# Fixed first blocks for every expert list, and expert weights spread over routing and the first blocks

## The chip, the cores and the metric

One Trainium2 chip, 8 cores, one program on all of them, each with its own 4096 of the 32768 tokens. The metric is the time of the slowest core in microseconds (us).

## The reference

```python
# x: (16, 2048, 1024), 8 experts of 1024 x 1024, top 2
def ffn(x):                       # x: layer-normed rows
    logits = x @ gate_w.T
    w, sel = jax.lax.top_k(logits, 2)
    w = softmax(w, axis=1)
    expert_out = einsum('nc,edc->ned', x, expert_w)
    return sum over the two chosen experts of w * expert_out

x = x + 0.5 * ffn(layernorm(x))
x = x + attn(layernorm(x))        # q, k: exp(-square/2) of projections; coeff = sum(q*k) per head; (coeff*v) @ Wo + bo
x = x + 0.5 * ffn(layernorm(x))
```

## The kernel before

Each core works through three parts. In the first, 32 tiles of 128 tokens are normed, transposed and gated; the normed rows go to DRAM, and GpSimd writes each token's number with an indirect DMA into the list of each of its two experts (routing). From the lists' lengths a table is made that says, for each of 71 blocks of 128 list entries, which expert it is of; GpSimd gathers a block's rows, TensorE multiplies them with that expert's 1024 x 1024 weights out of Wexp, and the product is scattered. The attention part follows, in which half of Wexp (experts 4 to 7) is lent to other buffers and restored afterwards from a bf16 copy in DRAM. The last part is the second routed layer, whose 78 blocks add into x_out.

The expert weights are f32 in DRAM and are cast by GpSimd's DMAs, in 64 portions (8 for each expert): 32 are issued ahead of all routing and 32 behind its first groups of tiles. TensorE waits for all 64 before the first block, and in the last part for the whole restored half.

Of the kernel before, what the change touches and what calls it, by code (L numbers as in the profile page):

```python
# [17 lines left out]
NT = 32  # L18
D = 1024
# [11 lines left out]

NROOM = [NE, 2 * (NE + 1)]
EW = 8
# [6 lines left out]
NYS = 4  # L40
NYO = [NYS, 6]
GA = 2
GB = 2
# [5 lines left out]
def build_program():  # L49
# [6 lines left out]
    c_bf = nc.dram_tensor("c_bf", [128, 832], F32, kind="ExternalInput")  # L56
    c_f32 = nc.dram_tensor("c_f32", [128, 72], F32, kind="ExternalInput")
    c_ids = nc.dram_tensor("c_ids", [128, 2 * NT * EW], I32, kind="ExternalInput")
# [19 lines left out]
    CB = sb("CB", [128, 832], BF16)  # L78
    CF = sb("CF", [128, 72], F32)
    IDS = sb("IDS", [128, 2 * NT * EW], I32)  # L80
# [26 lines left out]
    IDSW = IDS[:, :].bitcast(F32).rearrange("p (g k w) -> p g k w", k=2, w=EW)  # L107
    FARB = YB[0][:, 0:512].bitcast(I32)

# [13 lines left out]
    WG = CB[:, 512:576]  # L123
    IOTA8 = CF[:, 0:8]

    LISTAT = [CF[:, 8:16], CF[:, 48:64]]
    PB = [CF[:, 16:17], CF[:, 64:65]]
    PL = CF[:, 65:66]
    PASS = [CB[:, 576 + i * 128:576 + (i + 1) * 128] for i in range(2)]
# [20 lines left out]
    exp_saved = sem("exp_saved")  # L150
    exp_back = sem("exp_back")
    NBACK = 8 + 8 + 8
    qk_in = sem("qk_in")
# [49 lines left out]
    def uses(count, n, i):  # L203
        return len(range(i, count, n))
# [9 lines left out]
    def _(pe):  # L214
# [52 lines left out]
        def experts(f):  # L267
            def rows_transposed(b):
                pe.wait_ge(gathered[f][b % NXG[f]], 16 * (b // NXG[f] + 1))
                if b >= 2:  # L270
                    pe.wait_ge(rows_t[f], b - 1)
                transposes(XG[b % NXG[f]], T16[b % 2]).then_inc(rows_tr[f], 1)

            rows_transposed(0)
            for b in range(NB[f]):
                if b + 1 < NB[f]:
                    rows_transposed(b + 1)
                row = pe.alloc_register(f"expert{f}_{b}")
                pe.reg_load(row, ETAB[0:1, b:b + 1])
                at = pe.snap(row, donate=True, min_val=0, max_val=(NE - 1) * D)  # L280
                addresses = []
                pe.wait_ge(rows_t[f], b + 1)
                if b >= 2:
                    pe.wait_ge(y_lo[f], b - 1)
                    pe.wait_ge(y_hi[f], b - 1)
                at_h = [at, at + 512]
                for c in range(NCH):
                    for h in range(2):
                        ins = pe.matmul(bank[2 + 2 * (b % 2) + h][:, :], XT[b % 2][:, c * 128:(c + 1) * 128],  # L289
                                        Wexp[c][:, bass.ds(at_h[h], 512)],  # L290
                                        start=(c == 0), stop=(c == NCH - 1))
                        addresses.append(bass.RegisterHandle(ins.ins.ins[0].regref, pe.engine))
                for register in addresses + [pe.lower_val(v) for v in (at_h[0] * 2, at_h[1] * 2, at_h[1])] + [row]:
                    pe.free_register(register)
                ins.then_inc(y_mm[f], 1)
# [15 lines left out]
        tables(0)  # L311
        for e in range(NE):
            pe.wait_ge(exp_in[e], 16 * NCH)
        experts(0)
# [100 lines left out]
        tables(1)  # L415
        pe.wait_ge(exp_back, 16 * NBACK)
        experts(1)
# [3 lines left out]
    def _(ve):  # L421
# [79 lines left out]
        def tables(f):  # L501
# [6 lines left out]
            ve.drain()  # L508
            ve.tensor_copy(TBL[:, 0:8], TBI[:, 8:16])
            ve.drain()  # L510
# [6 lines left out]
            passed = TBL[:, 32:40]  # L517
            ve.tensor_scalar(passed, sums, PB[f], None, ALU.is_le)
            ve.drain()
# [3 lines left out]
            ve.tensor_reduce(TBL[:, 49:50], TBL[:, 40:48], AX.X, ALU.add)  # L523
            ve.tensor_scalar(EBB[:, :], TBL[:, 48:49], float(NE - 1), None, ALU.min)
            ve.scalar_tensor_tensor(TBL[:, 50:51], TBL[:, 48:49], float(CAP // 128), PB[f], ALU.mult, ALU.add)
            if f == 1:
                ve.drain()
                ve.tensor_tensor(TBL[:, 50:51], TBL[:, 50:51], PL, ALU.add)
            ve.memset(IDT[:, :], FAR)
            ve.tensor_copy(IDF32, ID)  # L530
# [10 lines left out]
            ve.drain()  # L541
            ve.tensor_scalar(IDXG[f], IDXS[:, 0:NB[f]], 1, None, ALU.logical_shift_right).then_inc(idx_done[f], 1)
            if f == 1:
                ve.wait_ge(w_tr, 1)
# [20 lines left out]
        for i in range(2):  # L565
            ve.memset(RS[i][:, :], 0.0)
        ve.memset(FARB, FAR).then_inc(far_set, 1)
        ve.wait_ge(cf_in, 16)
# [11 lines left out]
        ve.tensor_copy(RT[:, 0:NE], RS[0][:, :]).then_inc(sums_done[0], 1)  # L580
        ve.wait_ge(list_clear[0], 16 * NROOM[0])
        ve.wait_ge(list_clear[1], 16 * NROOM[1])
        for i in range(NYB):
            ins = ve.memset(YB[i][:, :], 0.0)
        ins.then_inc(rows_clear, 1)
        tables(0)
# [243 lines left out]
    def _(gp):  # L830
# [13 lines left out]
        def experts(f):  # L844
# [4 lines left out]
                                  bounds_check=last_list_block[f], oob_is_err=False).then_inc(ids_got[f], 16)  # L849
            gp.wait_ge(idx_done[f], 1)  # L850
            for i in range(NYS if f == 0 else 2):
                i = i if f == 0 else i + 2
                gp.wait_ge(xh_stored[f][i], 16 * (uses(NT, NYS, i) if f == 0 else uses(NT, 2, i - 2)))

            def gather(b):
# [7 lines left out]
            def scatter(b):  # L863
                gp.wait_ge(y_lo[f], b + 1)
                gp.wait_ge(y_hi[f], b + 1)
                if f == 1:
# [4 lines left out]
                    if b == NBP:  # L871
                        for i in range(NYO[1]):
# [7 lines left out]
                                      oob_is_err=False).then_inc(scattered[0][b % NYS], 16)  # L880

            for b in range(NXG[f]):
                gather(b)
            for b in range(NB[f]):
                if b >= 1 and b + NXG[f] - 1 < NB[f]:
                    gather(b + NXG[f] - 1)
                if f == 0 and b < 64:
                    attention_weights(b)
                scatter(b)
# [9 lines left out]

        def load_expert(e):  # L900
            for c in range(NCH):
                gp.dma_start(Wexp[c][:, e * D:(e + 1) * D], w_exp[e, :, c * D:(c + 1) * D]).then_inc(exp_in[e], 16)

        gp.dma_start(CB[:, :], c_bf[:, :]).then_inc(cb_in, 16)
        for e in range(4):
            load_expert(e)
        gp.wait_ge(ids_in, 16)
        gp.wait_ge(list_clear[0], 16 * NROOM[0])
        for g in range(NT // GA):
            list_rows(0, g, GA)  # L910
            if g % 2 == 1 and g < 8:
                gp.wait_ge(exp_in[g // 2], 16 * NCH)
                load_expert(4 + g // 2)
        gp.wait_ge(rows_clear, 1)
# [7 lines left out]
        gp.wait_ge(bo_in, 16)  # L922
        gp.wait_ge(list_clear[1], 16 * NROOM[1])
        for t in (0, 1):
# [13 lines left out]
    def _(sy):  # L938
# [8 lines left out]
        def clear_list(f):  # L947
            rows = lists[f][:, :].rearrange("(q p a) o -> q p (a o)", p=128, a=256 // EW)
            for q in range(NROOM[f]):
                sy.dma_start(rows[q, :, :], FARB).then_inc(list_clear[f], 16)  # L950

# [6 lines left out]
        clear_list(0)  # L958
        clear_list(1)
        for t in range(NT):  # L960
# [5 lines left out]

        sy.wait_ge(xhat_done[0], NT)
        for t in range(NXB):
            load_x(t, NXA)
        for e in range(4, NE):  # L970
            sy.wait_ge(exp_in[e], 16 * NCH)
        for c in range(NCH):
# [36 lines left out]
        for g in range(NPAIR):  # L1009
# [4 lines left out]
            if g >= 1:  # L1014
                tile_done(2 * g - 2)


        def back(c, lo, hi):
            sy.dma_start(Wexp[c][:, lo * D:hi * D], w_exp_bf[c, :, (lo - 4) * D:(hi - 4) * D]).then_inc(exp_back, 16)

        tile_done(NT - 3)
        sy.wait_ge(v_scaled, NSLOT)
        sy.wait_ge(bo_added, 2 * NT)
        for c in range(NCH):
            back(c, 6, 7)
        for c in (0, 1, 4, 5):
            back(c, 4, 6)
        sy.wait_ge(o_mm, 2 * NT)
        for c in range(NCH):
            back(c, 7, 8)  # L1030
        for c in (2, 3):
            back(c, 4, 6)
        for t in (NT - 2, NT - 1):
            tile_done(t)
        for c in (6, 7):
            sy.wait_ge(x2_stored[c], 16 * (NT // NXA))
            back(c, 4, 6)

# [9 lines left out]
def _pack_inputs(x, Wq, bq, Wk, bk, Wv, bv, Wo, bo, gate_w, expert_w):  # L1048
# [15 lines left out]
    c_bf[:, 704 + NBP:832] = 1.0  # L1064
    c_f32 = np.zeros((128, 72), np.float32)
    c_f32[:, 48:64] = (np.arange(16) + np.arange(16) // NE) * CAP
    c_f32[:, 64] = p % NBP
    c_f32[:, 65] = (p >= NBP) * ((NE + 1) * CAP // 128)
    c_f32[:, 0:8] = np.arange(8)
    c_f32[:, 8:16] = np.arange(8) * CAP  # L1070
    c_f32[:, 16] = p
    for i, b in enumerate((bq, bk, bv)):
# [20 lines left out]
```

## Time and profile before

| | us |
|---|---|
| median of 3 runs | 1483.2 (1466.16 to 1503.52) |
| the profiled execution | 1468.12, span of its slowest core 1466.6 |
| cores 0 to 3 / 4 to 7, spans | 1453.4 to 1466.6 / 1414.3 to 1432.3 |
| TensorE busy | 1146.5 (78%) |
| VectorE, ScalarE, GpSimd busy | 632.9, 697.8, 632.9 |

The span is of the profiled execution's slowest core, core 3. On the page, routing is the start, where TensorE is at 1 to 2 tenths; both expert parts show it at 9 tenths. The DMA line gives the mean busy share of the core's 16 DMA engines.

### The profile page before, as it was taken

Reading aid. Unit: us, or ns where it says so; the run is one execution under the profiler, and the core shown is the slowest. Engines: PE = TensorE matmul, PEld = TensorE weight load, DVE = VectorE, ACT = ScalarE, POOL = GpSimd, SP = SyncE. Lnnn points to the kernel's source line nnn. Section 1 sums busy time; section 2 is a strip of 40 time slices with the busy share of each in tenths; the row PEclk is TensorE's granted clock in tenths of the full one; section 3 lists DMA queues with packets and bytes.
Section 4 is the critical chain, followed back from the end, with each engine's and each line's share of the span. In section 5 each row is a group of like instructions: output and inputs, shape, how many; then the busy total and the mean of one; then the engine's idle time right before and its main releaser. Section 6 shows DMA issues by size and latency. Waiting matters only on the chain.

```text
span 1466.6 us, 31015 instructions; the slowest of 8 cores (1414.3 to 1466.6 us)
## 1 busy us (share of the span) xinstructions
PE 1146.5 (78%) x8672; PEld 741.8 (51%) x8672; DVE 632.9 (43%) x1756; ACT 697.8 (48%) x1323; POOL 632.9 (43%) x625
## 2 busy tenths in 40 slices
PE   1022221599999994899999999999993599999998
PEld 1011220255455552777777777777771255555554
DVE  3045555011111112678877787778854111211111
ACT  3045541233343342577776776767752143444433
POOL 4035344366666652122332222322222466666664
PEclk9999999999999996999999999999997699999999
DMA  9989967566666636233333333333118599989995
GB/s 198 187 222 234 236 164 271 159 161 167 157 163 159 161 101 175 84 116 116 102 111 124 108 123 118 117 102 117 45 67 261 125 182 171 163 154 188 180 168 87
DMA packets 90683, 221.74 MB, mean 151 GB/s; under 512 B 19029, under 2 KB 30677, under 8 KB 89504
## 3 DMA queue, kind: packets, MB, share of 16 engines
q0 software_dynamic: 51792, 110.65, 38.4%
q1 hardware_dynamic: 38736, 109.11, 22.8%
q8 instruction: 87, 1.43, 0.4%
q14 instruction: 68, 0.56, 0.1%
HBM read 154.60 MB, written 109.58 MB: 180 GB/s over the span
## 4 chain that ended last, share of the span: by engine, by line
PE 70%; issue 6%; SPq 5%; DMA 5%; another core or an unknown queue 4%; DVE 4%; ACT 3%; DVEq 1%; ACTq 1%; POOL 1%; POOLq 0%
PE P L289 35%; PE P L388 8%; PE P L217 7%; PE P L345 7%; PE P L351 6%; PE P L369 6%; SPq L950 4%; DMA xh_rows<-XH 2%; ACT XT L765 1%; DMA YB<-y_rows 1%; PE P L363 1%; DMA lists<-IDS,RWX 1%; ACT XH L681 1%; POOL lists L840 1%
## 5 line engine op out<-in xcount | busy, mean ns | idle before, releaser
L289 PE MATMUL P<-Wexp,XT 128*128 x2384 | 541.9, 380 | 2.3 <-issue 1.0
L289 PEld LDWEIGHTS P<-Wexp,XT 128*128 128x128 bf16 x2384 | 228.1, 98 | 252.9 <-issue 9.8
L217 PE MATMUL P<-CB,XH 128*128 128x128 bf16 x1072 | 95.8, 242 | 212.6 <-ACT XH L681 164.7
L840 POOL DMA_INDIRECT lists<-IDS,RWX x128 | 126.5, 988 | 222.3 <-issue 77.6
L217 PEld LDWEIGHTS P<-CB,XH 128*128 128x128 bf16 x1072 | 78.6, 108 | 232.2 <-issue 216.1
L693 ACT COPY XT<-P 128x1024 bf16<-128x1024 bf16 x149 | 150.4, 1009 | 64.8 <-PE P L217 63.0
L562 DVE TENSOR_SCALAR XB<-P,WROW 128x512 f32<-128x512 f32 x78 | 58.5, 750 | 254.3 <-PE P L289 241.7
L919 POOL TENSOR_TENSOR XB<-XB,Wexp 128x512 f32<-128x512 f32 x48 | 59.9, 1267 | 237.3 <-ACT XH L681 237.3
L874 POOL DMA_INDIRECT x_out<-XB,RWX x78 | 123.7, 1586 | 89.0 <-issue 66.5
L560 DVE CAST XH<-P 128x512 bf16<-128x512 f32 x71 | 49.1, 691 | 240.8 <-PE P L289 213.5
L712 ACT ACTIVATE XB<-P,WROW 128x512 f32<-128x512 f32 x78 | 53.6, 687 | 182.8 <-PE P L289 173.3
L351 PE MATMUL P<-Wexp,Wqk 128*128 128x256 bf16 x1024 | 136.2, 276 | 1.7 <-issue 1.6
L345 PE MATMUL P<-Wexp,Wqk 128*128 128x256 bf16 x1024 | 136.0, 277 | 1.2 <-ACT Wexp L758 1.2
L369 PE MATMUL P<-Wexp 128*128 128x256 bf16 x1024 | 133.9, 273 | 3.8 <-issue 3.8
L858 POOL DMA_INDIRECT YB<-xh_rows,RWX x111 | 114.8, 1035 | 42.0 <-issue 35.7
L388 PE MATMUL P<-Wexp 128*128 128x512 bf16 x512 | 123.8, 386 | 4.7 <-DVE TMP L465 3.1
L708 ACT CAST XH<-P 128x512 bf16<-128x512 f32 x71 | 41.6, 586 | 167.1 <-PE P L289 147.6
L878 POOL DMA_INDIRECT y_rows<-XH,IDXS x71 | 72.7, 1024 | 86.9 <-DVE XH L560 69.3
L351 PEld LDWEIGHTS P<-Wexp,Wqk 128*128 128x128 bf16 x1024 | 101.4, 99 | 15.7 <-issue 2.7
L369 PEld LDWEIGHTS P<-Wexp 128*128 128x128 bf16 x1024 | 99.7, 98 | 17.8 <-issue 6.0
L345 PEld LDWEIGHTS P<-Wexp,Wqk 128*128 128x128 bf16 x1024 | 96.8, 99 | 19.3 <-issue 1.5
L681 ACT ACTIVATE XH<-XB,LST 128x1024 bf16<-128x1024 f32 x80 | 99.2, 1241 | 6.0 <-issue 0.5
(109 smaller groups left out, 1423.7 us busy)
## 6 DMA issues: line engine op xcount, KB each, us to landing
XB<-x_in SPq DMA_DIRECT2D x56, 512.0 KB
Wexp<-w_exp POOLq DMA_DIRECT2D x64, 256.0 KB, 40.4
xh_rows<-XH SPq DMA_DIRECT2D x64, 256.0 KB
YB<-y_rows SPq DMA_DIRECT2D x32, 512.0 KB, 4.3
x_out<-XB SPq DMA_DIRECT2D x24, 512.0 KB, 2.7
w_exp_bf<-Wexp SPq DMA_DIRECT2D x8, 1024.0 KB
Wqk<-w_attn POOLq DMA_DIRECT2D x32, 128.0 KB
w_vo_bf<-w_attn POOLq DMA_DIRECT2D x32, 128.0 KB
```

What stands on the lines that cost most here:

```text
L217: ins = pe.transpose(dst16[:, c * 128:(c + 1) * 128], src[:, c * 128:(c + 1) * 128], ID)
L289: ins = pe.matmul(bank[2 + 2 * (b % 2) + h][:, :], XT[b % 2][:, c * 128:(c + 1) * 128], Wexp[c][:, bass.ds(at_h[h], 512)], start=(c == 0), ...
L345: ins = pe.matmul(R[3 * s % 4][:, 0:256], Wqk[:, c * D + dj * 128:c * D + (dj + 1) * 128], X2T[g % 2][c], start=(c == 0), stop=(c == NCH - 1))
L351: ins = pe.matmul(R[(3 * s + 1) % 4][:, 0:256], Wqk[:, NCH * D + c * D + dj * 128:NCH * D + c * D + (dj + 1) * 128], X2T[g % 2][c], start= ...
L369: ins = pe.matmul(R[(3 * s + 2) % 4][:, 0:256], Wv[c][:, dj * 128:(dj + 1) * 128], X2T[g % 2][c], start=(c == 0), stop=(c == NCH - 1))
L388: ins = pe.matmul(bank[6 + h][:, :], EQK[g % 2][c][:, j * 128:(j + 1) * 128], Wo[c][:, h * 512:(h + 1) * 512], start=(c == 0), stop=(c == ...
L681: se.activation(xh[:, :], xb[:, :], ACT.Identity, bias=st[:, 18:19], scale=st[:, 17:18]).then_inc(xhat_done[s], 1)
L693: se.copy(XT[b % 2][:, :], T16[b % 2][:, :]).then_inc(rows_t[f], 1)
L840: gp.indirect_dma_start(lists[f][:, :], bass.IndirectOffsetOnAxis(ap=RWI[:, col], axis=0), IDS[:, (2 * t + k) * EW:(2 * t + k + 1) * EW], ...
L858: gp.indirect_dma_start(XG[b % NXG[f]], None, xh_rows[f][:, :], bass.IndirectOffsetOnAxis(ap=IDXG[f][:, b:b + 1], axis=0), bounds_check=la ...
L874: gp.indirect_dma_start(x_out[:, :], bass.IndirectOffsetOnAxis(ap=IDXG[f][:, b:b + 1], axis=0), XB[b % NYO[1]][:, :], None, bounds_check=l ...
L878: gp.indirect_dma_start(y_rows[:, :], bass.IndirectOffsetOnAxis(ap=IDXS[:, b:b + 1], axis=0), XH[b % NYS][:, :], None, bounds_check=last_y ...
```

## The change

- The first block of every list (8 in the first layer, 8 in each half of the second) gets a fixed place: block b is the first block of expert b. Its weights' address is a constant. The table serves the other blocks only, with constants (BLKN, BLKE, BLKL) in place of PB and PL.
- TensorE waits for an expert's weights at that expert's first block, and not for all of them.
- The 64 portions are issued 1 behind each group of 2 tiles (16), then 8 behind the gather of the list entries, 12 behind the gathers of the first 4 blocks, and 4 in each following block until all are out. The attention weights follow, 2 in each of 32 blocks, from block 8 (1 in each of 64 blocks before).
- SyncE clears a list in fewer, larger DMAs from IDT, and clears the second layer's lists after the expert weights have landed; the x tiles for the attention part are also loaded after that. IDT's memset leaves the chain that makes the table.
- The restored half of Wexp is loaded expert by expert after the second layer's indices are done, with a semaphore for each expert (before: in three groups, from the end of the attention part on).

```diff
@@ TensorE, experts(f)
-                row = pe.alloc_register(f"expert{f}_{b}")
-                pe.reg_load(row, ETAB[0:1, b:b + 1])
-                at = pe.snap(row, donate=True, min_val=0, max_val=(NE - 1) * D)
+                first = b % (NB1, NBP)[f] if b % (NB1, NBP)[f] < NE else None
+                if first is None:
+                    row = pe.alloc_register(f"expert{f}_{b}")
+                    pe.reg_load(row, ETAB[0:1, b:b + 1])
+                    at = pe.snap(row, donate=True, min_val=0, max_val=(NE - 1) * D)
+                else:
+                    at = first * D
+                    if b < NE:
+                        if f == 0:
+                            pe.wait_ge(exp_in[b], 16 * NCH)
+                        elif b >= 4:
+                            pe.wait_ge(exp_back[b - 4], 16 * NCH)
...
-        for e in range(NE):
-            pe.wait_ge(exp_in[e], 16 * NCH)
         experts(0)
...
         tables(1)
-        pe.wait_ge(exp_back, 16 * NBACK)
         experts(1)
@@ VectorE, tables(f)
-            ve.tensor_copy(TBL[:, 0:8], TBI[:, 8:16])
+            ve.tensor_scalar(TBL[:, 0:8], TBI[:, 8:16], -1.0, 0.0, ALU.add, ALU.max)
...
-            ve.memset(IDT[:, :], FAR)
...
@@ GpSimd, experts(f)
+            if f == 0:
+                weights(8)
+            gp.wait_ge(idx_done[f], 1)
+            for i in range(NYS if f == 0 else 2):
+                i = i if f == 0 else i + 2
+                gp.wait_ge(xh_stored[f][i], 16 * (uses(NT, NYS, i) if f == 0 else uses(NT, 2, i - 2)))
             for b in range(NXG[f]):
                 gather(b)
+            if f == 0:
+                weights(12)
             for b in range(NB[f]):
                 if b >= 1 and b + NXG[f] - 1 < NB[f]:
                     gather(b + NXG[f] - 1)
-                if f == 0 and b < 64:
-                    attention_weights(b)
+                if f == 0 and b < NE:
+                    weights(4)
+                if f == 0 and NE <= b < NE + 32:
+                    attention_weights(2 * (b - NE))
+                    attention_weights(2 * (b - NE) + 1)
                 scatter(b)
@@ GpSimd
-        def load_expert(e):
-            for c in range(NCH):
+        parts = [(e, c) for e in range(NE) for c in range(NCH)]
+
+        def weights(n):
+
+            for e, c in parts[:n]:
                 gp.dma_start(Wexp[c][:, e * D:(e + 1) * D], w_exp[e, :, c * D:(c + 1) * D]).then_inc(exp_in[e], 16)
+            del parts[:n]
 
         gp.dma_start(CB[:, :], c_bf[:, :]).then_inc(cb_in, 16)
-        for e in range(4):
-            load_expert(e)
         gp.wait_ge(ids_in, 16)
-        gp.wait_ge(list_clear[0], 16 * NROOM[0])
+        gp.wait_ge(list_clear[0], 16 * (NROOM[0] // CLEAR))
         for g in range(NT // GA):
             list_rows(0, g, GA)
-            if g % 2 == 1 and g < 8:
-                gp.wait_ge(exp_in[g // 2], 16 * NCH)
-                load_expert(4 + g // 2)
+            weights(1)
@@ SyncE
         clear_list(0)
-        clear_list(1)
...
-        sy.wait_ge(xhat_done[0], NT)
+        for e in range(4, NE):
+            sy.wait_ge(exp_in[e], 16 * NCH)
         for t in range(NXB):
             load_x(t, NXA)
-        for e in range(4, NE):
-            sy.wait_ge(exp_in[e], 16 * NCH)
+        sy.wait_ge(far_set, 2)
+        clear_list(1)
         for c in range(NCH):
             sy.dma_start(w_exp_bf[c, :, :], Wexp[c][:, 4 * D:8 * D]).then_inc(exp_saved, 16)
...
+        sy.wait_ge(idx_done[1], 1)
         sy.wait_ge(v_scaled, NSLOT)
         sy.wait_ge(bo_added, 2 * NT)
-        for c in range(NCH):
-            back(c, 6, 7)
-        for c in (0, 1, 4, 5):
-            back(c, 4, 6)
         sy.wait_ge(o_mm, 2 * NT)
-        for c in range(NCH):
-            back(c, 7, 8)
-        for c in (2, 3):
-            back(c, 4, 6)
         for t in (NT - 2, NT - 1):
-            tile_done(t)
-        for c in (6, 7):
-            sy.wait_ge(x2_stored[c], 16 * (NT // NXA))
-            back(c, 4, 6)
+            sy.wait_ge(x2_stored[t % NXA], 16 * (NT // NXA))
+        for e in range(4, NE):
+            for c in range(NCH):
+                sy.dma_start(Wexp[c][:, e * D:(e + 1) * D],
+                             w_exp_bf[c, :, (e - 4) * D:(e - 3) * D]).then_inc(exp_back[e - 4], 16)
```

## Rows read from the trace of the kernel before

**Rows 1.** Windows of core 3: busy us (x instructions) by engine, granted clock, DMA share.

```profile
0.00:60.00 60.00, 4.68 (x56) 4.11 (x56) 11.94 (x44) 11.43 (x20) 17.92 (x37) 1.00 1.01 194
120.00:200.00 80.00, 17.91 (x245) 16.05 (x245) 41.65 (x212) 39.67 (x77) 38.60 (x50) 1.00 1.06 236
200.00:260.00 60.00, 8.75 (x121) 7.59 (x121) 31.48 (x162) 18.42 (x36) 23.32 (x24) 1.00 0.64 219
...
340.00:420.00 80.00, 79.40 (x485) 40.62 (x484) 13.82 (x20) 32.01 (x41) 53.38 (x61) 1.00 0.62 161
```

**Rows 2.** Chain that ended last, core 3, 215 to 330 us: start, length, what.

```profile
253.78 6.49 DMA lists<-IDS,RWX
...
274.36 4.05 PE P L289 x16
278.41 0.45 PE P L217 x8
278.86 3.45 PE P L289 x16
```

**Rows 3.** Expert weights' DMA issues on GpSimd, 0 to 300 us: min, median, max ns.

```profile
L902 POOL DMA_DIRECT2D Wexp<-w_exp x64: 532/610/804, 2.7 to 184.7; - x64
```

More of the change, by code:

```diff
@@ L30 @@
 NLIST = [NE, 2 * NE]
-NROOM = [NE, 2 * (NE + 1)]
+NROOM = [NE, 20]
 EW = 8
@@ L41 @@
 NYO = [NYS, 6]
+CLEAR = 4
 GA = 2
@@ L56, in build_program @@
     c_bf = nc.dram_tensor("c_bf", [128, 832], F32, kind="ExternalInput")
-    c_f32 = nc.dram_tensor("c_f32", [128, 72], F32, kind="ExternalInput")
+    c_f32 = nc.dram_tensor("c_f32", [128, 80], F32, kind="ExternalInput")
     c_ids = nc.dram_tensor("c_ids", [128, 2 * NT * EW], I32, kind="ExternalInput")
@@ L78, in build_program @@
     CB = sb("CB", [128, 832], BF16)
-    CF = sb("CF", [128, 72], F32)
+    CF = sb("CF", [128, 80], F32)
     IDS = sb("IDS", [128, 2 * NT * EW], I32)
@@ L107, in build_program @@
     IDSW = IDS[:, :].bitcast(F32).rearrange("p (g k w) -> p g k w", k=2, w=EW)
-    FARB = YB[0][:, 0:512].bitcast(I32)
     bank = [ctx.enter_context(nc.psum_tensor(f"P{i}", [128, 512], F32)) for i in range(8)]
@@ L126, in build_program @@
     LISTAT = [CF[:, 8:16], CF[:, 48:64]]
-    PB = [CF[:, 16:17], CF[:, 64:65]]
-    PL = CF[:, 65:66]
+    BLKN, BLKE, BLKL = ([CF[:, 64 + 3 * f + i:65 + 3 * f + i] for f in range(2)] for i in range(3))
     PASS = [CB[:, 576 + i * 128:576 + (i + 1) * 128] for i in range(2)]
@@ L150, in build_program @@
     exp_saved = sem("exp_saved")
-    exp_back = sem("exp_back")
-    NBACK = 8 + 8 + 8
+    exp_back = [sem(f"exp_back{e}") for e in range(4, NE)]
     qk_in = sem("qk_in")
@@ L291, in experts @@
                                         start=(c == 0), stop=(c == NCH - 1))
-                        addresses.append(bass.RegisterHandle(ins.ins.ins[0].regref, pe.engine))
-                for register in addresses + [pe.lower_val(v) for v in (at_h[0] * 2, at_h[1] * 2, at_h[1])] + [row]:
-                    pe.free_register(register)
+                        if first is None:
+                            addresses.append(bass.RegisterHandle(ins.ins.ins[0].regref, pe.engine))
+                if first is None:
+                    for register in addresses + [pe.lower_val(v) for v in (at_h[0] * 2, at_h[1] * 2, at_h[1])] + [row]:
+                        pe.free_register(register)
                 ins.then_inc(y_mm[f], 1)
@@ L517, in tables @@
             passed = TBL[:, 32:40]
-            ve.tensor_scalar(passed, sums, PB[f], None, ALU.is_le)
+            ve.tensor_scalar(passed, sums, BLKN[f], None, ALU.is_le)
             ve.drain()
@@ L523, in tables @@
             ve.tensor_reduce(TBL[:, 49:50], TBL[:, 40:48], AX.X, ALU.add)
[L524 to L528, printed above, removed]
-            ve.memset(IDT[:, :], FAR)
+            ve.tensor_scalar(EBB[:, :], TBL[:, 48:49], BLKE[f], float(NE - 1), ALU.add, ALU.min)
+            ve.scalar_tensor_tensor(TBL[:, 50:51], TBL[:, 48:49], float(CAP // 128), BLKL[f], ALU.mult, ALU.add)
             ve.tensor_copy(IDF32, ID)
@@ L542, in tables @@
             ve.tensor_scalar(IDXG[f], IDXS[:, 0:NB[f]], 1, None, ALU.logical_shift_right).then_inc(idx_done[f], 1)
+            if f == 0:
+                ve.memset(IDT[:, :], FAR).then_inc(far_set, 1)
             if f == 1:
@@ L566, in _ @@
             ve.memset(RS[i][:, :], 0.0)
-        ve.memset(FARB, FAR).then_inc(far_set, 1)
+        ve.memset(IDT[:, :], FAR).then_inc(far_set, 1)
+        for i in range(NYB):
+            ins = ve.memset(YB[i][:, :], 0.0)
+        ins.then_inc(rows_clear, 1)
         ve.wait_ge(cf_in, 16)
@@ L580, in _ @@
         ve.tensor_copy(RT[:, 0:NE], RS[0][:, :]).then_inc(sums_done[0], 1)
[L581 to L585, printed above, removed]
         tables(0)
@@ L849, in experts @@
                                   bounds_check=last_list_block[f], oob_is_err=False).then_inc(ids_got[f], 16)
[L850 to L853, printed above, removed]
             def gather(b):
@@ L880, in scatter @@
                                       oob_is_err=False).then_inc(scattered[0][b % NYS], 16)
+            if f == 0:
[4 more added lines that the diff above has]
+                gp.wait_ge(xh_stored[f][i], 16 * (uses(NT, NYS, i) if f == 0 else uses(NT, 2, i - 2)))
             for b in range(NXG[f]):
                 gather(b)
+            if f == 0:
+                weights(12)
             for b in range(NB[f]):
@@ L922, in _ @@
         gp.wait_ge(bo_in, 16)
-        gp.wait_ge(list_clear[1], 16 * NROOM[1])
+        gp.wait_ge(list_clear[1], 16 * (NROOM[1] // CLEAR))
         for t in (0, 1):
@@ L947, in clear_list @@
         def clear_list(f):
-            rows = lists[f][:, :].rearrange("(q p a) o -> q p (a o)", p=128, a=256 // EW)
-            for q in range(NROOM[f]):
-                sy.dma_start(rows[q, :, :], FARB).then_inc(list_clear[f], 16)
+            rows = lists[f][:, :].rearrange("(q p a) o -> q p (a o)", p=128, a=128)
+            for q in range(NROOM[f] // CLEAR):
+                sy.dma_start(rows[q, :, :], IDT[:, :]).then_inc(list_clear[f], 16)
         sy.dma_start(CF[:, :], c_f32[:, :]).then_inc(cf_in, 16)
@@ L1015, in _ @@
                 tile_done(2 * g - 2)
-        def back(c, lo, hi):
-            sy.dma_start(Wexp[c][:, lo * D:hi * D], w_exp_bf[c, :, (lo - 4) * D:(hi - 4) * D]).then_inc(exp_back, 16)
-        tile_done(NT - 3)
+        for t in (NT - 3, NT - 2, NT - 1):
+            tile_done(t)
+        sy.wait_ge(idx_done[1], 1)
         sy.wait_ge(v_scaled, NSLOT)
         sy.wait_ge(bo_added, 2 * NT)
-        for c in range(NCH):
-            back(c, 6, 7)
-        for c in (0, 1, 4, 5):
-            back(c, 4, 6)
         sy.wait_ge(o_mm, 2 * NT)
-        for c in range(NCH):
-            back(c, 7, 8)
-        for c in (2, 3):
-            back(c, 4, 6)
         for t in (NT - 2, NT - 1):
-            tile_done(t)
-        for c in (6, 7):
-            sy.wait_ge(x2_stored[c], 16 * (NT // NXA))
-            back(c, 4, 6)
+            sy.wait_ge(x2_stored[t % NXA], 16 * (NT // NXA))
[3 more added lines that the diff above has]
+                             w_exp_bf[c, :, (e - 4) * D:(e - 3) * D]).then_inc(exp_back[e - 4], 16)
         for i in range(NXA):
@@ L1064, in _pack_inputs @@
     c_bf[:, 704 + NBP:832] = 1.0
[L1065 to L1068, printed above, removed]
+    c_f32 = np.zeros((128, 80), np.float32)
     c_f32[:, 0:8] = np.arange(8)
     c_f32[:, 8:16] = np.arange(8) * CAP
-    c_f32[:, 16] = p
+    c_f32[:, 48:64] = (np.arange(16) + np.arange(16) // NE) * CAP
+    for f, n in enumerate((NB1, NBP)):
+        b, second = (p, 0) if f == 0 else (p % n, p >= n)
+        c_f32[:, 64 + 3 * f] = np.where(b < NE, -1, b - NE)
+        c_f32[:, 65 + 3 * f] = np.where(b < NE, b, 0)
+        c_f32[:, 66 + 3 * f] = np.where(b < NE, b * (CAP // 128), b - NE + 1) + second * ((NE + 1) * CAP // 128)
     for i, b in enumerate((bq, bk, bv)):
```

## The prediction

> Where the change acts first, routing, the DMA engines bound the kernel: their share is about 1 to 200 us, and TensorE gets through only 56 instructions (about three tiles) in the first 60 us, against 245 in the 80 us from 120 on, because 32 weight portions are queued ahead of the tiles [rows 1]. The last list entries land at 260, the first block starts at 274, and a warm block takes 3.45 + 0.45 = 3.9 us, so the first eight end near 304 [rows 2]. From there TensorE runs without a gap, so all that is won by then reaches the end.
>
> The change takes 48 of the 64 portions out of routing. At an estimated 1.5 us of all DMA engines each that is 72 us; routing then goes by its engines at about 4.5 to 5 us a tile, and the last entries should land near 172. But the 48 portions are not gone: they are 72 us of DMA behind routing, with some 16 us of gathers and scatters among them and about 6 us of latency ahead, so expert 7's weights land near 268 and block 7 ends near 272. That is 32 us earlier.
>
> Some comes back. GpSimd issues two attention portions in each of 32 blocks: it is busy 53.38 of 80 us now [rows 1], 2.6 us a block, and another 0.61 us [rows 3] with the gaps between issues brings it close to the 3.9 us of a block; the saved copy and the second clearing fall there too. I put 6 us on this. In the last part the restored half now starts only when the indices are done and takes 30 to 40 us, against some 20 us until block 4 needs it; I charge 3 us net, since routing's tail loses that traffic. Net gain 32 - 6 - 3 = 23 us: 1460.
>
> The strongest way to the other side: GpSimd falls behind in the 32 blocks with two portions, 0.5 us each (16 us), the restored experts hold the second layer up by 15 us, and the first blocks, starved of gathers queued behind weights, win only 10: 1504.
>
> I predict 1460 us, range 1432 to 1490; faster by over 2% 0.34, within 2% 0.54, slower by over 2% 0.12.

## The result and the profile after

The changed kernel is slower: 1.034 times the kernel before, 95% interval 1.0185 to 1.050, so it is slower, and most likely by more than 2%. Its profiled execution took 1531.66 us, with a span of 1530.1 us on its slowest core, against 1468.12 and 1466.6 us.

Some executions have a slow die with a lower granted clock, and ratios and times leave these out; in all others of either kernel one die's cores (four of the eight) still end 25 to 47 us after the other's. In the two profiled executions 20 to 30 us of that gap arise inside the attention part, which the change does not touch. Stages are therefore compared between cores of the earlier die: core 5 before (span 1432.3 us), core 3 after (1480.0 us). "An earlier core" below means such a core.

| start of, us | before, core 5 | after, core 3 | difference |
|---|---|---|---|
| block 0, first layer | 262.0 | 195.9 | -66.1 |
| block 8, first layer | 295.0 | 276.6 | -18.4 |
| end of the first layer | 546.1 | 569.9 | +23.8 |
| attention's matmuls | 570.5 | 591.8 | +21.3 |
| end of the attention's matmuls | 1080.4 | 1104.2 | +23.8 |
| block 0, second layer | 1121.4 | 1141.8 | +20.4 |
| block 8, second layer | 1154.3 | 1202.0 | +47.7 |
| end | 1432.3 | 1480.0 | +47.7 |

There are two losses, one in each expert layer. The slowest cores (3 before, 5 after) show both, with 24.3 us at the end of the first layer and 20.9 us in the first eight blocks of the second; another 15 us on them lie inside the attention part and are not explained here. The windows of core 3 after answer to [rows 1]; the columns are the same (busy us of PE, PEld, DVE, ACT and POOL, granted clock, DMA share, GB/s):

```profile
0.00:60.00 60.00, 14.96 (x196) 13.21 (x196) 37.38 (x162) 34.09 (x64) 15.63 (x22) 1.00 0.86 238
120.00:200.00 80.00, 17.90 (x184) 13.14 (x185) 32.48 (x181) 26.11 (x49) 46.84 (x62) 1.00 0.63 120
200.00:260.00 60.00, 29.33 (x145) 13.54 (x143) 4.15 (x6) 9.39 (x12) 25.89 (x36) 0.78 1.07 188
260.00:340.00 80.00, 45.75 (x216) 20.83 (x215) 6.22 (x9) 13.99 (x18) 25.23 (x31) 0.78 0.99 271
340.00:420.00 80.00, 74.90 (x440) 37.34 (x439) 12.45 (x18) 27.39 (x36) 59.89 (x74) 1.00 0.85 174
```

Routing starts at once (196 PE instructions in the first 60 us instead of 56). But from 200 to 340 us the DMA engines are full (share 1.07 and 0.99), TensorE is busy only about half of the time, and it still lacks work from 340 to 420 (74.90 of 80 us, DMA share 0.85; before 79.40 and 0.62).

The chain that ended last on core 3, after, between block 1 and block 16 (start, length, what), answers to [rows 2]:

```profile
201.77 3.45 PE P L298 x16
...
214.30 26.47 DMA YB<-xh_rows,RWX
...
252.21 18.08 DMA Wexp<-w_exp
...
270.77 5.55 PE P L298 x16
276.77 3.47 PE P L298 x16
...
283.19 13.29 DMA YB<-xh_rows,RWX
297.65 3.75 PE P L298 x16
...
304.35 28.76 DMA YB<-xh_rows,RWX
334.24 3.70 PE P L298 x16
338.38 3.47 PE P L298 x16
```

Until 276 us the chain hangs on the weights and on gathers issued between them, which was to be expected. Behind that, when all weights are there, single gathers still take 13.29 and 28.76 us; in the kernel before, the gather ahead of the first block took 3.38 us. What TensorE waited for on core 3, after, 190 to 380 us (us in total, times, longest):

```profile
PE P L217 <- DMA YB<-xh_rows,RWX: 65.2, 12, 14.4
PE P L298 <- DMA Wexp<-w_exp: 14.1, 2, 8.3
```

The DMA view of core 3, after, 271 to 338 us, shows who holds the DMA engines there: q1, SyncE's queue, has 68.4% of their time for 14.16 MB, and its issues are the bf16 copy (8 x 1 MB), the reload of x and the clearing of the second lists.

```profile
q1 hardware_dynamic: 2736, 14.16, 68.4%
q0 software_dynamic: 3024, 5.40, 33.8%
...
w_exp_bf<-Wexp SPq DMA_DIRECT2D x8, 1024.0 KB, 35.8
XB<-x_in SPq DMA_DIRECT2D x5, 512.0 KB, 9.8
lists<-IDT SPq DMA_DIRECT2D x5, 512.0 KB, 18.1
...
YB<-xh_rows,RWX POOLq DMA_INDIRECT x7, 17.9
```

Before, the second lists were cleared at the start of routing, and the copy and the reload ran at its end, where TensorE had almost nothing to do and only the last writes and the read of the lists needed the DMA engines. They did not run free of charge: on core 5 the last list write and the read took 6.84 and 8.23 us in the chain, against 2.12 and 5.82 us on core 3 after. The DMA view of core 5, before, 225 to 262 us (first line: busy tenths in 40 slices): the engines are full for the first two thirds of this stretch, mostly with q1, and then nearly idle until the gathers.

```profile
DMA  9999999999999999999999999999420000055747
...
q1 hardware_dynamic: 1453, 9.46, 70.3%
q0 software_dynamic: 716, 1.13, 10.4%
```

The second loss: what TensorE waited for on core 3, after, 1120 to 1220 us. The first line has no counterpart before. It is two waits, ahead of block 5 (1.90 us) and of block 6 (23.09 us).

```profile
PE P L298 <- DMA Wexp<-w_exp_bf: 25.0, 2, 23.1
PE P L217 <- DMA YB<-xh_rows,RWX: 10.1, 2, 9.4
```

### The profile page after: what moved, and what is told of

The parts are those of the page before. It is cut to its first block, busy times and chain, and to the rows that moved or that the text cites. A ratio compares the mean times of both kernels' runs of the same rounds, so it can differ in the third digit from the quotient of the medians.

```text
span 1530.1 us, 30519 instructions; the slowest of 8 cores (1473.3 to 1530.1 us)
## 1 busy us (share of the span) xinstructions
PE 1184.2 (77%) x8672; PEld 750.9 (49%) x8672; DVE 634.0 (41%) x1754; ACT 698.0 (46%) x1323; POOL 632.4 (41%) x625
## 4 chain that ended last, share of the span: by engine, by line
PE 60%; DMA 11%; issue 10%; another core or an unknown queue 4%; DVE 4%; ACT 4%; SPq 2%; ACTq 2%; POOL 1%; DVEq 1%; POOLq 0%
PE P L298 28%; PE P L397 7%; PE P L354 6%; DMA YB<-xh_rows,RWX 6%; PE P L360 6%; PE P L378 6%; PE P L217 5%; DMA Wexp<-w_exp_bf 2%; SPq L1040 2%; DMA Wexp<-w_exp 1%; ACTq L681 1%; PE P L372 1%; DMA YB<-y_rows 1%; DVE XH L567 1%
## 5 line engine op out<-in xcount | busy, mean ns | idle before, releaser
L298 PE MATMUL P<-Wexp,XT 128*128 (+1 forms) x2384 | 566.7, 392 | 39.7 <-DMA Wexp<-w_exp_bf 16.5
L298 PEld LDWEIGHTS P<-Wexp,XT 128*128 128x128 bf16 x2384 | 234.0, 100 | 311.5 <-issue 84.1
L360 PE MATMUL P<-Wexp,Wqk 128*128 128x256 bf16 x1024 | 138.9, 276 | 12.0 <-issue 11.6
L354 PE MATMUL P<-Wexp,Wqk 128*128 128x256 bf16 x1024 | 137.2, 279 | 1.2 <-ACT Wexp L763 1.2
L217 PE MATMUL P<-CB,YB 128*128 128x128 bf16 x888 | 71.5, 227 | 74.9 <-DMA YB<-xh_rows,RWX 73.2
L360 PEld LDWEIGHTS P<-Wexp,Wqk 128*128 128x128 bf16 x1024 | 100.9, 99 | 27.9 <-issue 15.0
L217 PEld LDWEIGHTS P<-CB,YB 128*128 128x128 bf16 x888 | 60.6, 101 | 104.6 <-issue 83.6
```

The source lines that it names most:

```text
L217: ins = pe.transpose(dst16[:, c * 128:(c + 1) * 128], src[:, c * 128:(c + 1) * 128], ID)
L354: ins = pe.matmul(R[3 * s % 4][:, 0:256], Wqk[:, c * D + dj * 128:c * D + (dj + 1) * 128], X2T[g % 2][c], start=(c == 0), stop=(c == NCH - 1))
L360: ins = pe.matmul(R[(3 * s + 1) % 4][:, 0:256], Wqk[:, NCH * D + c * D + dj * 128:NCH * D + c * D + (dj + 1) * 128], X2T[g % 2][c], start= ...
```

## The experiments

Ratios are to the kernel before on the same chip, over 2, 3, 4, 7 and 7 executions of the five kernels in their order. A time "on the earlier die" is the median of its four cores in each of these executions, and the median of that (before 1427 us, the changed kernel 1480 us); the changed kernel was run separately. The intervals of the first three ratios overlap that of the changed kernel, so what an edit gave back is read from the stages and from the earlier die, where the medians of single executions don't overlap (1474 to 1480 us in the changed kernel, at most 1466 us with any of the edits).

### The restore issued early again

```diff
-                            pe.wait_ge(exp_back[b - 4], 16 * NCH)
+                            pe.wait_ge(exp_back[max(b - 5, 0)], 16 * NCH)
...
+        def back(c, lo, hi):
+            done = exp_back[max(lo - 5, 0)]
+            sy.dma_start(Wexp[c][:, lo * D:hi * D], w_exp_bf[c, :, (lo - 4) * D:(hi - 4) * D]).then_inc(done, 16)
...
-        sy.wait_ge(idx_done[1], 1)
+        tile_done(NT - 3)
         sy.wait_ge(v_scaled, NSLOT)
         sy.wait_ge(bo_added, 2 * NT)
+        for c in range(NCH):
+            back(c, 6, 7)
+        for c in (0, 1, 4, 5):
+            back(c, 4, 6)
         sy.wait_ge(o_mm, 2 * NT)
+        for c in range(NCH):
+            back(c, 7, 8)
+        for c in (2, 3):
+            back(c, 4, 6)
         for t in (NT - 2, NT - 1):
-            sy.wait_ge(x2_stored[t % NXA], 16 * (NT // NXA))
-        for e in range(4, NE):
-            for c in range(NCH):
-                sy.dma_start(Wexp[c][:, e * D:(e + 1) * D],
-                             w_exp_bf[c, :, (e - 4) * D:(e - 3) * D]).then_inc(exp_back[e - 4], 16)
+            tile_done(t)
+        for c in (6, 7):
+            sy.wait_ge(x2_stored[c], 16 * (NT // NXA))
+            back(c, 4, 6)
```

> The changed kernel, but with experts 4 to 7 restored as before the change, in three groups from the end of the attention part on; the first blocks still wait only for their own experts. Theory (the second layer lost about 26 us because the restore is issued only when the indices are done and then shares the DMA engines with the gathers): the first eight blocks of the second layer take 31 to 34 us again instead of 57 to 60, and nothing else moves, so an undisturbed core ends near 1454 instead of 1480. Rival (the late restore is harmless, the loss is the clock after a pause or the fixed blocks themselves): those eight blocks still take 50 us or more and the core ends near 1480.

Measured: ratio 1.0148 (1.0028 to 1.0268); 1448 us on the earlier die. On its core 1 the first eight blocks of the second layer take from 1135.5 to 1167.6, 32 us, against 59 us (1136.2 to 1195.3) on core 1 of the changed kernel. TensorE's waits on core 1 at the second layer's start (1110 to 1190 us) no longer name the restore; the largest is one that the kernel before has too (14.4 us on core 5):

```profile
PE P L262 <- DVE XT L541: 13.5, 1, 13.5
PE P L217 <- DMA YB<-xh_rows,RWX: 5.3, 2, 4.8
```

The theory holds, and the rival falls: fixed blocks with an early restore take 32 us, so neither they nor the clock after a pause made the loss.

### SyncE's 14 MB held back

```diff
             for q in range(NROOM[f] // CLEAR):
+                if f == 1:
+                    sy.wait_ge(y_mm[0], 46 + q)
                 sy.dma_start(rows[q, :, :], IDT[:, :]).then_inc(list_clear[f], 16)
...
         for t in range(NXB):
+            sy.wait_ge(y_mm[0], 40 + t)
             load_x(t, NXA)
         sy.wait_ge(far_set, 2)
         clear_list(1)
         for c in range(NCH):
+            sy.wait_ge(y_mm[0], 51 + 2 * c)
             sy.dma_start(w_exp_bf[c, :, :], Wexp[c][:, 4 * D:8 * D]).then_inc(exp_saved, 16)
```

> The changed kernel, but SyncE's 14 MB of the first expert layer (x reload, clearing of the second lists, bf16 copy of experts 4 to 7) wait for block 40 and are paced over blocks 40 to 65 instead of starting at once when the weights have landed. Theory (blocks 8 to 14 stall because their gathers share the DMA engines with that burst): block 15 starts about 30 us earlier, near 308 instead of 338 to 346, and the first layer ends near 541 to 545 instead of 570, so an undisturbed core ends near 1452. Rival (the gathers are late because they stand behind weight and attention portions in GpSimd's own queue): block 15 stays near 338 and the gain is under 5 us.

Measured: ratio 1.0107 (1.0064 to 1.015); 1456 us on the earlier die. On core 1 block 15 starts at 307 us (336 on core 1 of the changed kernel), and the first layer ends at 547.8 (569.0). The chain of core 1 there has gathers of 6 us in the place of those of 13 and 29:

```profile
279.20 3.47 PE P L298 x16
...
285.62 6.27 DMA YB<-xh_rows,RWX
...
293.02 3.78 PE P L298 x16
...
299.76 6.01 DMA YB<-xh_rows,RWX
...
307.36 3.40 PE P L298 x15
```

The theory holds: the burst made the stall of blocks 8 to 14. The rival has a part at most: in blocks 0 to 7 gathers do stand among the portions, and this edit leaves that stretch as it was (block 8 starts at 275 us, against 276).

### One attention portion a block

```diff
-                if f == 0 and NE <= b < NE + 32:
-                    attention_weights(2 * (b - NE))
-                    attention_weights(2 * (b - NE) + 1)
+                if f == 0 and NE - 1 <= b < NE + 63:
+                    attention_weights(b - NE + 1)
```

> The changed kernel, but with one attention portion in each of blocks 7 to 70 instead of two in each of blocks 8 to 39. If two portions a block overload GpSimd or its DMA queue, blocks 16 to 69 come down from 4.17 us each to the 3.97 of before, about 9 us, with at most 5 us more off the stall of blocks 8 to 14: an undisturbed core ends near 1466 to 1471. If the doubled rate costs nothing, the time stays at 1480.

Measured: ratio 1.0235 (1.0103 to 1.0367); 1465 us on the earlier die, 15 us less than the changed kernel. On core 1 block 15 starts at 328 us instead of 336, and the first layer ends at 552.4 instead of 569.0. About half of the gain (8 us) is ahead of block 15, which fits a burst of SyncE's that meets half the portions, though this run alone does not show it. The other 9 us are what was expected of blocks 16 to 69. From 340 to 420 us TensorE is busy 78.23 us on core 1 and the DMA share is 0.59, against 74.90 and 0.85 on core 3 with two portions a block.

### All three edits

The diffs are those above, together.

> All three edits together (early restore, paced SyncE traffic, one attention portion a block). If the three causes are separate and complete, the parts add: 1480 - 26 - 30 - 9 = 1415 on an undisturbed core, about 12 us under the kernel before (1427 on its undisturbed cores), with the first layer ending near 532 to 536 against 545 before. If another cause stands behind them (gathers behind weights, the lower clock), the core stays at or above 1427.

Measured: ratio 0.997 (0.9914 to 1.0027), the same as the kernel before; 1435 us on the earlier die, not 1415, and 8 us above the kernel before there. The parts do not add. The early restore's part is independent (the second layer's first eight blocks take 32.6 us on core 1). The other two draw on one resource: the first layer ends at 551.0 us with both, at 547.8 with SyncE's traffic held back alone and at 552.4 with one portion a block alone. Blocks 8 to 14 no longer stall (27.3 us), but later blocks do. Windows of core 1 of this kernel:

```profile
340.00:400.00 60.00, 59.80 (x371) 30.97 (x369) 10.64 (x16) 22.79 (x31) 39.59 (x46) 1.00 0.59 154
400.00:440.00 40.00, 34.93 (x202) 16.89 (x200) 5.97 (x9) 13.60 (x18) 22.11 (x26) 1.00 0.89 222
440.00:480.00 40.00, 35.29 (x198) 17.26 (x197) 5.53 (x8) 12.30 (x16) 22.58 (x26) 0.96 0.88 245
480.00:520.00 40.00, 32.77 (x186) 15.56 (x184) 5.53 (x8) 12.50 (x16) 22.43 (x26) 0.97 0.91 252
```

TensorE is full until 400 us, with a DMA share of 0.59, and falls to 82 to 88% as soon as SyncE's traffic starts behind block 40, with a share near 0.9; GpSimd is less busy there (22 of 40 us) than in the kernel before (53.38 of 80, [rows 1]). In the kernel before, the first layer ends at 546.1 on core 5.

### All three edits, most of the copy left out

The diff is against the kernel with all three edits.

```diff
-        for c in range(NCH):
+        for c in range(1):
             sy.wait_ge(y_mm[0], 51 + 2 * c)
             sy.dma_start(w_exp_bf[c, :, :], Wexp[c][:, 4 * D:8 * D]).then_inc(exp_saved, 16)
...
-        sy.wait_ge(exp_saved, 16 * NCH)
+        sy.wait_ge(exp_saved, 16)
...
-            sy.dma_start(Wexp[c][:, lo * D:hi * D], w_exp_bf[c, :, (lo - 4) * D:(hi - 4) * D]).then_inc(done, 16)
+            sy.dma_start(Wexp[c][:, lo * D:hi * D], w_exp_bf[0, :, (lo - 4) * D:(hi - 4) * D]).then_inc(done, 16)
```

> The kernel with all three edits, and 7 of the 8 MB of the bf16 copy of experts 4 to 7 left out (only the first of eight pieces is written, and every piece of the restore reads it, so the second expert layer's products with experts 4 to 7 are not the reference's; blocks, routing and all other work are unchanged). Theory (in that kernel the blocks from 41 on are held by DMA traffic that no longer has a free stretch to run in, 4.6 us a block against 3.97): the first layer ends 9 to 14 us earlier, near 538 to 541 instead of 550, and an undisturbed core at 1421 to 1426 instead of 1434. Rival (GpSimd's issue rate or the clock after the pauses holds these blocks): the first layer still ends near 550 and the core near 1434.

Measured: in the first layer as expected: it ends at 538.3 us on core 1, 12.7 us earlier than with the whole copy. From 480 to 520 us, where the copy ran in the kernel with all three edits, core 1 shows

```profile
480.00:520.00 40.00, 39.65 (x241) 20.22 (x240) 6.92 (x10) 14.64 (x20) 26.62 (x30) 1.00 0.61 154
```

so TensorE is full again and the share back at 0.61, with GpSimd busier (26.62 us against 22.43): its issue rate was not the limit. The whole did not follow: ratio 0.9976 (0.9914 to 1.0038), 1436 us on the earlier die. On core 1 46 us lie between the last output matmul of the attention part and the second layer's first block, against 37 to 42 on core 1 of the other kernels, and on cores 0, 2 and 3 49 to 53 us. Every piece of the restore reads the same 1 MB here, which no other kernel does, and its transfers took longer. DMA views of core 1 of the kernel with the whole copy (1055 to 1125 us) and of this one (1045 to 1117 us), the first issue line of each, and the last list write in the chain of each:

```profile
Wexp<-w_exp_bf SPq DMA_DIRECT2D x16, 256.0 KB, 6.5
...
Wexp<-w_exp_bf SPq DMA_DIRECT2D x16, 256.0 KB, 10.5
...
1100.55 5.94 DMA lists<-IDS,RWX
...
1087.16 12.23 DMA lists<-IDS,RWX
```

So the longer stretch comes from this kernel's own shortcut: the restore is slower, and the last list writes wait beside it. The shared 1 MB is the only way in which the two kernels differ in this stretch, but it was not tried by itself. This run speaks for the first layer only.

## Why the prediction was wrong

It forecast 1460 us, 23 us less than the kernel before; the kernel became 3.4% slower. The main cause is DMA traffic moved out of stretches in which little waited for the DMA engines into stretches in which TensorE lives from one gather, or one weight, to the next. It happens twice: the first layer ends 23.8 us later, and the first eight blocks of the second layer take 60 us instead of 33. On a core of the die that ends earlier ("an earlier core": core 5 before, core 3 after) 18 us are won by block 8, 42 us are lost in the rest of the first layer and 24 us at the start of the second, 48 us in all.

**Routing and the first eight blocks: right in mechanism, close in size.** The prediction put the last list entries near 172 us and expert 7's weights near 268, because 48 portions of weights leave routing but must still be carried behind it. The gather of list entries, which waits for those entries, went out at 173.0 us, and block 7 started at 270.8. The forecast gain of 32 us at that point was measured against a late core, though, and a little short of it: it had block 7 end near 304 us where that core, 3, ended it at 307.3. The cores before reach block 8 between 290 and 310 us, after all between 276 and 283. On an earlier core the gain was 18.4 us. The 1.5 us a portion is the prediction's own estimate and no trace ahead of it shows it; in the changed kernel 48 portions with 18 gathers and scatters among them took 97 us (174 to 271) at a full DMA share.

**"From there TensorE runs without a gap, so all that is won by then reaches the end", less 6 us: this is the step that failed.** It took over a property of the kernel before, in which routing had carried SyncE's 14 MB (the bf16 copy of experts 4 to 7, the reload of x, the clearing of the second lists). All of these now wait for the last weights, so the change drags them along to exactly the point at which TensorE has caught up and lives from gather to gather. The prediction named the copy and the clearing and put 6 us on them and the doubled attention portions together; what they cost was 42 us. On core 3 the seven blocks 8 to 14 took 62 us (277 to 338 us), on an earlier core before 28 us (295 to 323): 34 us. The rest of the layer took 8 us more, 232 against 223.5 us. With SyncE's traffic held back to blocks 40 to 65, and the attention portions still doubled, block 15 started at 307 us instead of 336 and a core ended at 1456 us instead of 1480: the burst made 29 of the 34 us.

**The doubled attention portions: the size was wrong, the reason is open.** The prediction feared GpSimd's issue rate. Put back to one a block they returned 15 us (1465 us), more than the whole 6 us allowed. With two portions a block GpSimd was busy 59.89 of 80 us (340 to 420 us) and the DMA share was 0.85; with one it was busy 51.78 and the share was 0.59. No run separates the two there. With one portion a block GpSimd was not the limit: in the kernel that also has the restore early and SyncE's traffic held back, that traffic running and TensorE at 32.77 us of 40, GpSimd was busy 22.43 us; with most of the copy left out it was busy 26.62 us and TensorE 39.65. The Trainium skill says what the queues share, in "DMA: Bandwidth & Descriptors", section "Issuing engines are not separate DMA queues": transfers started by different engines run on the same 16 DMA engines and interleave. The trace agrees: gathers issued by GpSimd took 13 and 29 us beside SyncE's burst, and 6 us when it was held back.

**The second layer's restore: the size was wrong.** The prediction charged 3 us net, from a restore of 30 to 40 us against 20 us until block 4 needs it. It reasoned as if the restore had the DMA engines to itself. Issued after the indices it meets the gathers of the first eight blocks and the accumulating scatters: on core 3 it took 61 us, and from 1129 to 1198 us its 8.39 MB held 47.0% of the DMA engines' time and GpSimd's transfers 40.6%. The eight blocks took 27 us longer, and routing's tail became 3.4 us shorter. On core 5 after, in the chain of waits, the indices are ready at 1184.2, SyncE then issues the 32 pieces for 25 us, and block 6 starts at 1240.9, 56 us later, behind one last wait for the restore:

```profile
1184.23 0.21 DVE RWX L547
...
1209.69 30.76 DMA Wexp<-w_exp_bf
...
1240.91 5.82 PE P L298 x16
```

Before, the same 8.4 MB came while the attention part ended and routing's tail went through short chains of small operations; they cost that tail little, 41.0 us from the last output matmul to the first block against 37.6 us after. With the restore issued early again the eight blocks took 32 us and a core ended at 1448 us instead of 1480: the proof for the second half.

**The clock is a companion, not the cause.** The granted clock is 0.78 of full from 200 to 340 us, where it was 1.00 before; that is a mean over stretches at the full level and at half of it (0.50 from 215 to 225 us). After the last wait for weights block 7's matmuls take 5.55 us instead of 3.45. It falls in stretches in which TensorE waits half of the time; when the waits for the restore were taken away, the time came back without any change to TensorE's work.

**What stays.** With the restore issued early, one attention portion a block and SyncE's 14 MB held back to blocks 40 to 65, all together, the slowest core has the time of the kernel before (0.997, 0.9914 to 1.0027), and an earlier core takes 8 us more (1435 against 1427): the 18 us won by block 8 are then spent in the rest of the first layer, on the 14 MB that no longer have an idle stretch to run in. Leaving 7 of the copy's 8 MB out of that kernel ended the first layer 12.7 us earlier, which shows DMA time as what holds it. The total did not follow: in that kernel every piece of the restore reads the same 1 MB, a piece of 256 KB took 10.5 us instead of 6.5, and the last list writes beside it 12.23 instead of 5.94 (core 1), so the stretch ahead of the second layer became longer; the shared 1 MB was not tried by itself. Fixed first blocks by themselves were not tried.

## What to carry to other kernels

When loads are deferred so that work can start earlier, list everything that waits for those loads to be complete (copies, reloads, clears): it moves too, and its new place may be the worst one. Price a transfer by what shares the DMA engines with it at that moment, not by its size alone, and move traffic only into stretches whose DMA share is low and where the next thing needed is not itself a DMA. "Just in time" wins nothing at a stage's start if the loads cost little before, as those of the restore did.

## What the runs showed of the hardware

A 256 KB gather issued behind weight portions of its own queue landed after 26.47 us, one beside SyncE's plain transfers after 28.76 us, and one with nothing but the next three gathers beside it after 3.38 us. In the first layer, whose gathers run 4 blocks ahead, TensorE was full with a DMA share near 0.6 and fell to 82 to 88% near 0.9, long before the share read 1. The share alone does not decide: the second layer's gathers run 8 blocks ahead, and there TensorE was full at 0.98 (core 5 before, 1154 to 1200 us, the columns being busy us of TensorE, its weight loads, VectorE, ScalarE and GpSimd, then granted clock, DMA share and GB/s):

```profile
1154.00:1200.00 46.00, 46.00 (x286) 23.71 (x284) 9.01 (x12) 19.11 (x24) 31.09 (x24) 1.00 0.98 180
```

The two layers differ in more than that depth (the scatter, the size of the transfers), so whether a deeper gather would have saved the first layer was not tried.
